# Layer 1 of a two-layer gated attention kernel: values weighed ahead of the projections, a bank for each projection, scale work spread

## The diff under test

On TensorE, from the third head on, the weighing of values stands directly behind the turning, and the value and key units behind it. A value unit in a head that also has a key unit goes through the first bank of `ps_t`, once ScalarE has copied the turned half out of it; the next turning waits until ScalarE has taken the values. On VectorE the block maxima of the second and third weight matrices are found in other places: two reductions around the layer norm and the low keys ahead of the first scores, one behind the third pair's low keys, one in the second head. The scale steps, all in the third to fifth head before, stand in the third to sixth, and the scalars that only the feed-forward needs become a step of the fourteenth head. The clamp of the weights, on float32 ahead of the square, stands behind the rounding and works on its bfloat16 result; GpSimd multiplies that result by its scale in place.

```diff
+BESIDE_KEYS = {unit for units in FILL for unit in units if unit[0] == "V" and len(units) > 1}
...
+STEPS = [() for _ in range(HEADS)]
+STEPS[2:6] = (0,), (1, 2), (3,), (4,)
+STEPS[13] = (5,)
...
-        banks = {"j": ps_j[:, :], "o": ps_o[:, :], "s0": ps_s[:, 1, 0:512], "s1": ps_s[:, 1, 512:1024]}
+        banks = {"j": ps_j[:, :], "o": ps_o[:, :], "t": ps_t[:, 0, :], "s0": ps_s[:, 1, 0:512], "s1": ps_s[:, 1, 512:1024]}
...
+            if unit in BESIDE_KEYS:
+                return "t"
             return "o" if unit in IN_PS_O else "j"
...
-                pool.tensor_tensor(blocks(sub(w_fp4, i)), blocks(sub(w_raw, i)),
+                pool.tensor_tensor(blocks(sub(w_fp4, i)), blocks(sub(w_fp4, i)),
                                    spread(sub_blocks(2, i), SUB), ALU.mult).then_inc(G["wfp4"], 1)
...
                     elif before:
                         pe.wait_ge(*copied(L, *before))
+                        if L is L1 and half == 0:
+                            free("t")
...
                     turn_probs(L1, t)
-                    for unit in MIDST[t]:
-                        fill(L1, unit)
-                    if t >= L1.side:
+                    if t < L1.side:
+                        for unit in FILL[t]:
+                            fill(L1, unit)
+                    else:
                         weigh_values(L1, t // L1.side - 1, L1.chunks[t % L1.side])
-                    for unit in LATE[t]:
-                        fill(L1, unit)
+                        for unit in MIDST[t] + LATE[t]:
+                            if bank_of(L1, unit) == "t":
+                                former["t"] = copied(L1, t, 0)
+                            fill(L1, unit)
                     last(t)
...
-                act.wait_ge(G["wclamped"], i + 1)
+                act.wait_ge(G["wover"], i + 1)
...
                 low_early(2, (1,))
+                largest(2, 0)
                 for t in range(HEADS):
...
                 take_weighed(L1, L1.groups - 2)
-                for i in QUANT[HEADS - 2]:
-                    weights_to_grid(i)
                 take_weighed(L1, L1.groups - 1)
...
             layernorm()
-
+            largest(1, 0)
...
+                if step == 5:
+                    dve.tensor_scalar(sc[:, 3:5], s_both, 1.0 / FP4_MAX, None, ALU.mult)
+                    then(dve.reciprocal(sc[:, 5:7], s_both))
+                    dve.tensor_scalar(sc[:, 5:7], sc[:, 5:7], UNSCALED, None, ALU.mult)
+                    dve.tensor_scalar(gsc[:, 3, 0:2], gsc[:, 0, 0:2], s_in_[:, :], None, ALU.mult)
+                    then(dve.tensor_scalar(gsc[:, 3, 2:3], gsc[:, 0, 2:3], s_down[:, :], None, ALU.mult))
+                    then(dve.reciprocal(gsc[:, 3, :], gsc[:, 3, :]))
+                    then(dve.tensor_scalar(sc[:, 13:14], gsc[:, 3, 2:3], tg[:, 3:4], None, ALU.mult))
+                    return
...
-            def clamp_weights(i):
-                m, j = divmod(i, MCOLS // SUB)
-                dve.wait_ge(G["wover"], i + 1)
-                clamp(w_raw[:, m, j * SUB:(j + 1) * SUB]).then_inc(G["wclamped"], 1)
...
-                w = w_raw[:, m, j * SUB:(j + 1) * SUB]
+                cols = slice(j * SUB, (j + 1) * SUB)
+                w, q = w_raw[:, m, cols], w_fp4[:, m, cols]
                 dve.wait_ge(G["wsquare"], i + 1)
                 then(add_grid(w, w_square[:, i % 2, :]))
-                off_grid(w, w_square[:, i % 2, :], w).then_inc(G["wgrid"], 1)
+                then(off_grid(w, w_square[:, i % 2, :], q))
+                clamp(q).then_inc(G["wgrid"], 1)
...
             def between1(t):
-                if t == 0:
-                    largest(1, 0)
-                    largest(1, 1)
                 for kind, p, half in MIDST[t]:
                     if kind == "K":
                         low_keys1(p, half, banks[bank_of(L1, (kind, p, half))])
-                if t < 2:
-                    largest(2, t)
-                for step in ((), (), (0, 1, 2), (3,), (4,))[t] if t < 5 else ():
+                if t == 1:
+                    largest(2, 1)
+                for step in STEPS[t]:
                     weight_scales(step)
-                for i in QUANT[t - 1] if t else []:
-                    clamp_weights(i)
                 for i in QUANT[t - 2] if t >= 2 else []:
                     weights_to_grid(i)
...
             low_early(1)
+            largest(1, 1)
             low_queries1(0)
```

More of the change, by code:

```diff
@@ L244, in build @@
             "k1", "k1hi", "k1lo", "parthi", "ctxlo", "part", "q1", "q1hi", "q1lo", "j", "v1out",
-            "wblkmax", "gmax", "wscale", "wover", "wclamped", "wsquare", "wgrid", "wfp4",
+            "wblkmax", "gmax", "wscale", "wover", "wsquare", "wgrid", "wfp4",
             "y1", "wturned", "centred", "xq", "turn_xq", "xqT", "gu", "silu", "hid", "hscale", "clamped", "square", "hq0", "hq1", "turn_h", "hT0", "hT1", "down",
@@ L1331, in weight_scales @@
                 then(dve.tensor_scalar(gsc[:, 0, :], gsc[:, 1, :], FP8_MAX * FP4_MAX, None, ALU.mult))
-                dve.tensor_scalar(gsc[:, 1, :], gsc[:, 0, :], 1.0 / FP4_MAX, None, ALU.mult)
                 dve.tensor_scalar(gsc[:, 2, :], wmax[:, :], UNSCALED / (FP8_MAX * FP4_MAX), None, ALU.mult)
[L1335 to L1341, removed]
+                then(dve.tensor_scalar(gsc[:, 1, :], gsc[:, 0, :], 1.0 / FP4_MAX, None, ALU.mult))
                 for m in range(NMAT):
```

## What the kernel has to compute

```python
# per batch of 2: x (512, 256), ctx (1024, 256)
x = x + tanh(g_xattn[0]) * attention0(layernorm(x), ctx)      # 16 heads of 16
x = x + tanh(g_ffn[0]) * ternary_linear(layernorm(x))         # rounded activations
# layer 1: 16 heads of 64, with an additive bias on the scores
q, k, v = split_heads(ln(x) @ Wq.T), split_heads(ctx @ Wk.T), split_heads(ctx @ Wv.T)
weights = softmax(q @ k.T * 256 ** -0.5 + bias)
x = x + tanh(g_xattn[1]) * (weights @ v) @ Wp.T
# layer 1, feed-forward: activations and the three weights are fake-quantized
def fake_quant_nvfp4(x, global_scale):          # weights: global_scale = 448 * 6 / max|w|
    xb = x.reshape(..., 16)                     # blocks of 16
    sc8 = clip(max|xb| / 6 * global_scale, 0, 448).astype(float8_e4m3fn)
    dq = sc8 / global_scale
    a = clip(|xb| / dq, 0, 6)
    return sign(xb) * nearest_of(0, .5, 1, 1.5, 2, 3, 4, 6)(a) * dq
hidden = silu(linear(x, gate_w)) * linear(x, up_w)
x = x + tanh(g_ffn[1]) * linear(hidden, down_w)
```

## Where the time went without the edit

| | |
|---|---|
| time, median of 3 runs (lowest, highest) | 204.36 us (203.7, 205.69) |
| time of the profiled execution | 204.47 us |
| span of its slowest core, core 1 (all: 197.8 to 202.7) | 202.7 us |
| busy on core 1: TensorE, VectorE, ScalarE, GpSimd | 179.9, 146.0, 120.7, 61.5 us |
| TensorE busy in 4 us, from 94, 98, 102, 106 us | 2.72, 3.34, 2.95, 4.00 us |
| granted clock in the same stretches | 1.00, 0.77, 0.50, 0.88 |
| VectorE busy in the same stretches | 3.86, 3.79, 3.83, 0.16 us |
| mean of one: block maxima (L1216, 128 x 1024), maxima of scores (L1104) | 1.21, 1.22 us |
| mean of one: exponential (L869), copy of values (L985), high part (L960), low part of keys (L1206) | 1.15, 0.58, 0.60, 0.68 us |

### Profiler output for the unedited kernel

The page is one execution under the profiler, slowest core; times in us unless marked ns, Lnnn a source line. Parts: engine busy times, 40 slices in busy tenths (PEclk is TensorE's granted clock), DMA queues, the critical chain, the costliest instruction groups (busy, mean ns, idle before and its releaser), DMA issues.

```text
span 202.7 us, 4153 instructions; the slowest of 8 cores (197.8 to 202.7 us)
## 1 busy us (share of the span) xinstructions
PE 179.9 (89%) x1618; PEld 144.8 (71%) x1618; DVE 146.0 (72%) x314; ACT 120.7 (60%) x212; POOL 61.5 (30%) x70
## 2 busy tenths in 40 slices
PE   7398899999899999989679989899898999997763
PEld 7146797777667888877567868778687898785651
DVE  3027999898799856696983768646686799185992
ACT  5244789998761464675452766547665698076430
POOL 7019540004579400000040433427234365200000
PEclk9759999999999999999859999999999999999996
DMA  5953968799897000000000000000002300000000
GB/s 114 228 191 87 210 161 199 173 268 289 302 312 291 0 3 0 3 0 0 2 0 5 0 0 3 0 0 5 0 0 79 131 0 5 0 3 0 3 0 26
DMA packets 5251, 15.68 MB, mean 77 GB/s; under 512 B 1008, under 2 KB 2032, under 8 KB 4336
## 3 DMA queue, kind: packets, MB, share of 16 engines
q1 hardware_dynamic: 4800, 15.21, 26.4%
q10 hardware_dynamic: 432, 0.20, 0.4%
HBM read 11.09 MB, written 0.13 MB: 55 GB/s over the span
## 4 chain that ended last, share of the span: by engine, by line
PE 48%; DVE 23%; SPq 10%; DMA 8%; issue 5%; ACT 3%; POOL 2%; DVEq 0%; POOLq 0%
PE ps_j L533 10%; SPq L357 9%; PE ps_o L645 8%; PE ps_j L522 7%; PE ps_s L598 5%; PE ps_t L539 5%; DMA t_wk<-wk_dram 4%; DMA t_ctxT<-ctxT_dram 4%; DVE t_wblk L1216 3%; PE ps_s L522 3%; PE ps_s L689 3%; DVE t_k_lo L1206 2%; PE ps_t L784 2%; DVE t_probs L1104 2%; PE ps_s L809 2%
## 5 line engine op out<-in xcount | busy, mean ns | idle before, releaser
L869 ACT ACTIVATE t_probs<-t_probs,t_negmax 128x1024 f32<-128x1024 f32 x32 | 36.9, 1153 | 12.9 <-DVE t_negmax L1104 12.8
L539 PE MATMUL ps_t<-t_ident,t_probs 128*128 128x128 f32 x216 | 30.8, 282 | 0.8 <-DVE t_pt L1124 0.6
L881 ACT ACTIVATE t_pt<-ps_t 128x512 f32<-128x512 f32 x43 | 24.1, 597 | 11.7 <-PE ps_t L539 11.6
L539 PEld LDWEIGHTS ps_t<-t_ident,t_probs 128*128 128x128 f32 x216 | 25.0, 143 | 6.9 <-issue 2.9
L645 PE MATMUL ps_o<-t_pt,t_v 128*64 128x128 f32 (+1 forms) x448 | 25.5, 281 | 0.1
L645 PEld LDWEIGHTS ps_o<-t_pt,t_v 128*64 128x64 f32 (+1 forms) x448 | 18.7, 127 | 4.5 <-issue 3.0
L1104 DVE CUSTOM_DVE_ANT_0 t_probs<-ps_s,t_mask_bias 128x1024 f32<-128x1024 f32 x16 | 19.4, 1219 | 2.3 <-PE ps_s L582 2.2
L441 POOL TENSOR_SCALAR t_rec_wide<-t_rec 128x128 f32<-128x128 f32 x12 | 4.1, 342 | 55.6 <-DVE t_rec L1115 39.3
L1104 DVE CUSTOM_DVE_ANT_0 t_probs<-ps_s,t_fside 128x1024 f32<-128x1024 f32 x16 | 19.4, 1216 | 2.1 <-PE ps_s L598 2.1
L533 PE MATMUL ps_j<-t_wv_hi,t_ctx_hi 128*128 128x256 f32 x56 | 17.5, 312 | 3.2 <-DVE t_k_lo L1206 3.2
L1206 DVE TENSOR_TENSOR t_k_lo<-ps_j,t_k_hi 128x512 fp32r<-128x512 f32 x10 | 6.8, 684 | 18.0 <-ACT t_k_hi L960 18.0
(11 more groups left out here) (232 smaller groups left out, 409.2 us busy)
## 6 DMA issues: line engine op xcount, KB each, us to landing
t_w_raw<-w_ff_dram SPq DMA_DIRECT2D x3, 1024.0 KB, 9.9
t_k<-t_k_hi SPq DMA_DIRECT2D x16, 128.0 KB, 2.4
t_k<-t_k_lo SPq DMA_DIRECT2D x16, 128.0 KB, 2.4
t_wk<-wk_dram SPq DMA_DIRECT2D x1, 1024.0 KB, 8.9
t_wq<-wq_dram SPq DMA_DIRECT2D x1, 1024.0 KB, 9.4
t_wv<-wv_dram SPq DMA_DIRECT2D x1, 1024.0 KB, 12.0
t_wp<-wp_dram SPq DMA_DIRECT2D x1, 1024.0 KB, 5.0
t_ctxT<-ctxT_dram SPq DMA_DIRECT2D x2, 256.0 KB, 6.5
```

Of the source, the lines that this page charges most:

```text
L539: mm = pe.transpose(bank[:, i * P:(i + 1) * P], piece, eye)
L869: act.activation(probs[:, t % NB, :], probs[:, t % NB, :], ACT.Exp, scale=-1.0, bias=negmax[:, n, t:t + 1], accum_out=den[:, n, t:t + 1]). ...
L881: act.activation(pt[:, g % 2, t % L.side, chunks, :].rearrange("p c q -> p (c q)"), turn_bank(L, t, half)[0], ACT.Copy).then_inc(s["copyac ...
```

## Forecast, written ahead of the run

VectorE was taken to hold TensorE back early in layer 1, TensorE to set the time from 107 us. Gains 0.9 + 1.9 + 1.1 + 2.5 + 2.2 = 8.6 us, less about 1.5, leave 7.1: 197.3 us, range 194.5 to 201.0.

## Timing with the edit

New time over old: 0.969, so faster.

The changed kernel takes 198.21 us (median of 4 runs, 197.84 to 198.65) against 204.52 us for the kernel before in the same comparison. The ratio is 0.969, 95% interval 0.964 to 0.974: 6.3 us faster. The profiled execution has a span of 196.4 us on its slowest core, core 4, against 202.7 us on core 1 before. The work did not change: TensorE has 1618 matrix products in both.

The account below looks back on a forecast made before the run.

Parts of the forecast that it names:

- what was given back: About 1.5 us taken back: later scales delay ScalarE's square and next copies, values share the turned bank, clock loss differs between cores.
- the spreading of the scale steps: Scale steps on VectorE spread over four heads, to take scale arithmetic out of the queue ahead of the keys' low part.
- a wait of 1.1 us: First stretch: TensorE waits 1.1 us for a low part of keys that stands behind the scale arithmetic; counted as won.
- Early in layer 1 VectorE holds TensorE back: Claimed cause of the early waits; from 107 us on TensorE sets the time itself, with small gaps.
- the wait of 0.9 us for maxima: First stretch: TensorE waits 0.9 us for maxima standing behind three block-maximum reductions; counted as won.
- The four later waits: Later TensorE waits, 2.2 us together, that should go once values beside keys have a bank of their own.
- The early holes: TensorE's waits in the first stretch: 0.9 us for maxima, 1.9 for a value copy, 1.1 for a low part of keys.
- the clock: Granted clock 0.50 from 102 to 106 us slows products there; estimated 2.5 us of loss, counted as won.
- The turning's wait for the values in its bank: Values share the bank of the turned probabilities, so turning can wait for the value copy; within the 1.5 us taken back.
- The way to the other side: Shared bank ties turn, copy and value unit into one loop: some ten heads wait about 1.3 us each, ending near 209 us.

## Afterwards

### Why the prediction was right on the time and wrong in part on the cause

The time was forecast as 197.3 us, with 194.5 to 201.0 as the range; it came to 198.2 us, from 204.5. That it came so near is in part luck: what was won and what was given back were both sized about 2 to 3 us too small, and the errors cancelled. One piece of work that was counted on, the spreading of the scale steps, turned out a loss.

In what follows the first stretch runs from the scores of the second pair of heads to those of the fourth, the second from there to those of the eighth, the third from there to the last output projection.

**The main cause is TensorE's order together with the bank of its own for values.** With that part alone, and VectorE's queue as before, the kernel took 197.3 us against 203.9: as much as the whole change wins. Before, value and key units shared one bank, so a key unit could not start before ScalarE's copy of the values (one wait of 1.9 us on the slowest core), nor a value unit before VectorE's low part of the keys (five waits, 3.2 us). With two banks and the weighing in between, the slow answer of ScalarE or VectorE falls into time in which TensorE has other work.

**The step that failed: spreading the scale steps was counted among the gains.** The prediction put a wait of 1.1 us down to the scale arithmetic ahead of the low part of the keys, which is what the trace shows, and counted on spreading that arithmetic over four heads to remove it. With the new banks nobody waits for it: with the steps of the first matrix put back into one head the first stretch is 18.3 us, as in the changed kernel, and the time is 195.2 us against 198.2. So the spreading won nothing there and cost 2.4 to 3 us later.

**"Early in layer 1 VectorE holds TensorE back" was half of it.** A late copy or low part is a hole only if TensorE's next unit wants the same bank, so either side can close a part of it; only the wait of 0.9 us for maxima is VectorE's alone. With VectorE's part alone (reductions and scale steps moved, TensorE as before) the first stretch fell from 23.6-25.1 us to 20.6 us, with TensorE's part alone to 20.7 us, with both to 18.3 us. The two differ behind it. TensorE's part won another 2.3 to 2.9 us in the second stretch; VectorE's part lost 1.3 to 1.5 us there and 0.9 us in the third, and so ended at 202.1 us, 1.7 us faster than before. The prediction named both parts, but did not say which would win which early wait, or what one would be worth without the other.

**The four later waits were mis-sized: 2.2 us forecast, 3.9 us measured.** That they would go was right. The second stretch was 49.0 us before and is 45.2 us in the changed kernel with ScalarE's first square moved, which takes the new hole out of it. The waits listed are shorter than what they cost. One of these heads before, from its predecessor's key unit to the next scores (rows of the chain; `ps_j` L522 and L529 are key units, L533 and L540 value units):

```profile
126.87 1.64 PE ps_j L522 x6
128.51 0.02 issue
128.53 0.61 ACT t_k_hi L960
129.14 0.03 issue
129.17 0.70 DVE t_k_lo L1206
129.87 0.04 issue
129.91 1.68 PE ps_j L533 x12
131.59 1.02 PE ps_o L645 x16
132.62 0.26 PE ps_o L650
132.88 1.58 PE ps_j L522 x6
134.46 1.59 PE ps_s L598 x12
```

The same head after:

```profile
134.36 1.39 PE ps_j L529 x6
135.75 0.87 PE ps_t L546 x8
136.62 1.02 PE ps_o L654 x16
137.65 0.26 PE ps_o L659
137.91 1.44 PE ps_t L540 x12
139.35 1.39 PE ps_j L529 x6
140.73 1.59 PE ps_s L605 x12
```

It takes 7.6 us before and 6.4 us after; a pair of heads takes 12.6 and 11.6 us. The wait that the profile lists is 0.5 us in each pair. The rest is in the key units, counted from start to start: the two of a pair take 1.64 us behind a weighing and 1.58 us behind the small product `ps_o` L650 before, and 1.39 us each directly behind a value unit after. The Trainium skill, in "Perfetto Trace Analysis", section "Tensor Engine Instruction (MATMUL, LD_WEIGHTS)", says that the profiler works out the end of a matrix product and does not observe it. The rows fit that: value products of one unit start 0.12 us apart and are listed with 0.28 us each. So idle time listed before a product is less sure than the distance between starts, which gave 1.0 us in a pair where the listed wait gave 0.5.

**The early holes and the clock were sized 3.9 and 2.5 us and were 5.4 and 1.5 us.** Core 4 before kept a granted clock of 1.00 through the first stretch and needed 23.6 us for it; core 1, whose clock was 0.50 from 102 to 106 us, needed 25.1 us; after, every core needs 18.25 us. So the holes cost 5.4 us and the lower clock, the 1.2 GHz of its two levels, 1.5 us more. What slow products take at such a place is partly taken out of the next wait: core 4's wait for the low part of keys was 1.9 us, core 1's 1.1, and core 1 is where the prediction read its waits. Cores 0 and 3 had granted clocks of 0.76 to 0.82 near the hole and needed 23.6 us all the same: there that wait was 0.3 and 0.4 us.

**What is given back was named rightly and sized too small: 1.5 us forecast, 4.5 us measured.** The prediction said that with the scales a head later ScalarE's square would wait in its own queue and hold up the copies. It does, for 2.0 us of TensorE's time. With the square put behind those copies the kernel took 194.5 us in place of 198.2. The 3.7 us are 2.0 us of wait in every core and 1.6 us of lower clock behind it, which core 4 and three others had (48.7 to 48.8 us for the second stretch against 47.2 elsewhere); the slowest core sets the time. By the two ratios to the kernel before, the square's place is worth 3.0 us. The other 0.9 us is in the third stretch. It appears in every kernel with VectorE's part and in none without. The trace points to the scalars of the feed-forward, now in the fourteenth head between the last maxima and the rounding, as VectorE reaches the weighed values late; no run took them out, so that stays argued. The turning's wait for the values in its bank, which the prediction also feared, does not show in the changed kernel; with TensorE's part alone it is there once, 0.5 us. The sum with measured terms: 5.4 + 1.5 + 3.9 - 4.5 = 6.3 us, against 6.3 us of both time and span. As its terms are read from the three stretches, it has to come out; it says where the time went, and the runs with one thing moved say why.

**The way to the other side did not come.** A wait of 1.3 us in each of ten heads for the shared bank would have needed the value unit to stand close to the copies. That it can is shown by the bank without the order: a wait in each of nine heads, 3.2 us together, and 201.7 us. The weighing placed in between is what avoids it. The order without the bank is slower than before, 206.2 us, with nine waits of 7.4 us together.

### What to carry to other kernels

A wait has two sides: what is slow to free the buffer, and who wants it so soon. Before work is moved out of the slow engine's queue, look at whether the waiting engine can do something else first in another buffer; here that was worth 6.5 us. The queue work on top of it took 2.5 us from the first stretch, and the whole change still was no faster (198.2 against 197.3 us), as it gave that back later; with the scale steps left in one head it was worth 2.2 us on top (195.2 us). When a producer is moved later in one queue, follow its consumer in every other in-order queue and move it too: one square left in its old place cost 3.0 to 3.7 us. Take what a recurring wait costs from the period of the loop, not from the listed wait.

### What the runs showed of the hardware

- In one execution of the changed kernel the same hole of about 2 us was followed by a lower clock on four cores (0.67 from 106 to 110 us on core 4) and by none on the four others (1.00 on core 1). From 114 to 154 us all eight cores had a granted clock of 1.00, with TensorE busy throughout.
- Some of VectorE's instructions take longer beside GpSimd's. The bfloat16 clamp of 128 x 512 took 0.29 or 0.30 us in seven of eleven cases on core 4 of the changed kernel and 1.04 us in the other four. Each of those four overlaps a float32 multiply of GpSimd, which itself took 1.52 us where it took 1.06 us elsewhere. A tiny multiply of 128 x 2 that took 0.17 us before took 0.85 us and ended with such a multiply. A maximum of scores beside GpSimd, at 156.22 us, kept its 1.21 us. One of the four and the tiny multiply, VectorE first, then GpSimd (core 4 after):

```profile
155.26 1.04 DVE L1369 TENSOR_SCALAR t_w_fp<-t_w_fp 128x512 bf16<-128x512 bf16 x1
157.62 0.85 DVE L1339 TENSOR_SCALAR t_scalars<-t_scalars 128x2 f32<-128x2 f32 x1
```

```profile
154.63 1.52 POOL L471 TENSOR_TENSOR t_w_raw<-t_w_raw,t_wblk 128x512 f32<-128x512 f32 x1
157.40 1.06 POOL L471 TENSOR_TENSOR t_w_raw<-t_w_raw,t_wblk 128x512 f32<-128x512 f32 x1
```
